# A GRU scan that shares TensorE with a mixture of experts: down units ahead of up units in each step

### What is the reference?

```python
def cell(h, x):                                   # 512 steps, one after the other
    gi = x @ W_ih + b_ih
    gh = h @ W_hh + b_hh                          # [4, 512] @ [512, 1536]
    r = sigmoid(i_r + h_r); z = sigmoid(i_z + h_z)
    n = tanh(i_n + r * h_n)
    return (1.0 - z) * n + z * h

def _mlp(x, w1, w2, w3):                          # x: the states, 2048 rows of 512
    a = x @ w1.T; b = x @ w3.T
    return (silu(a) * b) @ w2.T

y = _mlp(xf, sw1, sw2, sw3)                       # shared, 704 hidden
for e in range(16):                               # experts, 352 hidden each
    y += _mlp(xf, w1[e], w2[e], w3[e]) * dw[:, e:e+1]
x = x + y
```

### What does the change do?

In the step loop of TensorE, `take(ups, ...)` moves behind the two calls that take down units. The number of units of each kind in each step stays, and so does every other engine's program.

```diff
                     for p in weigh_at[i]:
                         weigh(f, p)
-                    take(ups, UPS[i] - (UPS[i - 1] if i else 0))
                     if i < len(LEFT) and f >= 1:
                         take(downs, LEFT[i])
                     if i >= EXPERTS:
                         take(downs, DOWNS[i] - DOWNS[i - 1])
+                    take(ups, UPS[i] - (UPS[i - 1] if i else 0))
             f = NBLK - 1
             logits(f)
```

### Where does the old version spend its time?

One profiled execution on the slowest core, in us unless ns is written; L12 is line 12 of the kernel. 1 busy time (PEld: TensorE's weight loads), 2 busy tenths in 40 slices (PEclk: granted clock), 3 DMA queues, 4 the chain that ended last, 5 costly groups with the idle time before them and its releaser, 6 DMA issues.

```text
span 2843.5 us, 158391 instructions
## 1 busy us (share of the span) xinstructions
PE 2648.8 (93%) x69058; PEld 1965.4 (69%) x69058; DVE 1974.1 (69%) x7087; ACT 1039.1 (37%) x3509; POOL 1165.2 (41%) x2955
## 2 busy tenths in 40 slices
PE   5589898997799999999999999999999999999999
PEld 2234343443355578888888888888888888888888
DVE  3766757575166687777778777787877877777722
ACT  3363625435122233333333333333333333333333
POOL 0532212203122245545545554454545455455444
PEclk9599999999899999999999999999999999999999
DMA  3201001020500023223323332322332232233254
GB/s 145 96 2 32 20 19 29 5 43 9 112 4 4 4 82 110 87 86 112 89 82 95 105 90 86 108 89 82 95 110 88 89 108 87 78 99 89 82 147 134
DMA packets 186198, 215.62 MB, mean 76 GB/s; under 512 B 76448, under 2 KB 127904, under 8 KB 184224
## 3 DMA queue, kind: packets, MB, share of 16 engines
q1 hardware_dynamic: 184352, 201.29, 23.9%
q10 hardware_dynamic: 1152, 4.19, 0.4%
HBM read 188.65 MB, written 16.78 MB: 72 GB/s over the span
## 4 chain that ended last, share of the span: by engine, by line
PE 62%; DVE 6%; issue 2%; POOL 1%; ACT 1%; DMA 1%; DVEq 0%; SPq 0%; POOLq 0%; ACTq 0%
PE ps L1051 26%; PE ps L1076 23%; PE ps L1091 11%; PE ps L1065 2%; DVE turn_n L931 1%; DVE turn L934 1%; DVE npre L937 1%; DVE fresh L944 1%; ACT cand L846 1%; DVE hcur L949 1%; DVE hcur L946 1%; POOL hidf L774 1%; DMA w<-in_w 1%; DMA gi<-gi_scratch 0%; DVE h L947 0%
## 5 line engine op out<-in xcount | busy, mean ns | idle before, releaser
L1051 PE MATMUL ps<-whh,hcur 128*32 128x128 f16 x49152 | 793.2, 220 | 59.8 <-DVE hcur L949 28.9
L1051 PEld LDWEIGHTS ps<-whh,hcur 128*32 128x32 f16 x49152 | 697.2, 97 | 200.1 <-DVE hcur L949 163.0
L1076 PE MATMUL ps<-hb,w 128*128 128x256 f16 x6400 | 784.9, 274 | 2.9 <-issue 2.0
L1076 PEld LDWEIGHTS ps<-hb,w 128*128 128x128 bf16 x6400 | 604.3, 98 | 98.0 <-DMA w<-in_w 1.4
L766 POOL COPY hb<-hcur 128x32 f16<-128x32 f16 x512 | 169.8, 332 | 665.3 <-DVE hcur L949 665.3
L839 ACT ACTIVATE r<-ur 128x16 f32<-128x16 f32 x512 | 110.6, 216 | 888.2 <-DVE ur L925 888.2
L1091 PE MATMUL ps<-hid,w 128*128 128x256 f16 x3200 | 428.4, 273 | 2.5 <-POOL hid L786 1.8
L1091 PEld LDWEIGHTS ps<-hid,w 128*128 128x128 bf16 x3200 | 312.4, 98 | 42.5 <-issue 5.2
L774 POOL TENSOR_TENSOR hidf<-up 128x256 f32<-128x256 f32 x400 | 291.7, 729 | 98.9 <-POOL hid L786 51.4
L786 POOL TENSOR_TENSOR hid<-hidf,hid 128x256 f16<-128x256 f32 x400 | 269.0, 673 | 62.4 <-ACT hid L835 62.4
L922 DVE STREAM_TRANSPOSE turn<-ps 128x128 f32<-128x128 f32 x512 | 161.7, 316 | 171.5 <-PE ps L1051 161.8
(11 more groups left out here) (137 smaller groups left out, 3288.3 us busy)
## 6 DMA issues: line engine op xcount, KB each, us to landing
w<-in_w SPq DMA_DIRECT2D x400, 256.0 KB, 2.7
w<-in_w SPq DMA_DIRECT2D x400, 128.0 KB, 2.7
gi_scratch<-stage SPq DMA_DIRECT2D x48, 256.0 KB, 2.6
gi<-gi_scratch SPq DMA_DIRECT2D x7, 1536.0 KB, 8.2
x2T<-in_xT SPq DMA_DIRECT2D x4, 1024.0 KB, 7.4
out<-xo ACTq DMA_DIRECT2D x8, 512.0 KB, 4.5
stage<-in_W_hh SPq DMA_DIRECT2D x1, 3072.0 KB, 11.0
x2T<-in_W_ih SPq DMA_DIRECT2D x1, 3072.0 KB, 11.7
```

Of the source, the lines that this page charges most:

```text
L1051: mm = pe.matmul(ps[j * COLS:(j + 1) * COLS, bank, 0:P], hcur[:, k], whh[:, s, k, at:at + P], start=(k + s == 0), stop=(k == KT - 1 and s ...
L1076: mm = pe.matmul(ps[:, UB[u], w * TOK:(w + 1) * TOK], w13[:, u, w, k], hb[:, f % 2, s, k].rearrange("p b t -> p (b t)"), start=(w + k + s ...
```

### How fast was the old version?

| | |
|---|---|
| median of 3 runs | 2842.96 us (2837.81 to 2844.52) |
| profiled execution | 2845.31 us, span 2843.5 us |
| PE busy | 2648.8 us (93%) |
| PEld busy | 1965.4 us (69%) |
| DVE busy | 1974.1 us (69%) |
| ACT busy | 1039.1 us (37%) |
| POOL busy | 1165.2 us (41%) |
| scan matmuls (L1051) | 793.2 us, x49152 |
| up matmuls (L1076) | 784.9 us, x6400 |
| down matmuls (L1091) | 428.4 us, x3200 |
| DMA w<-in_w, 256 KB and 128 KB, x400 each | 2.7 us from issue to landing |

### What did the forecast say?

The prediction took the scan's recurrence to bound each step, TensorE nearly full beside it. Late sigmoids added 1.6 us a block, 11 us over 7 blocks, with the tail untouched, against 2843 us before: 2855 us, range 2842 to 2870.

### Did it help?

Slower: a run takes 0.69% more time than it did.

The kernel with the down units first takes 2859.95 us (median of 4 runs, 2857.79 to 2863.44), the kernel before 2841.02 us in the same comparison (4 runs, 2837.81 to 2844.52). The ratio is 1.0069, 95% interval 1.0052 to 1.0086: 0.69% slower, about 19 us. The profiled execution took 2861.25 us, its span is 2859.4 us (2843.5 before). The trace of the kernel before is of an execution that took 2845.31 us, longer than the four timed here, so the two traces lie 15.9 us apart and not 19.

A forecast was written before the change was run, and what follows sets the result against it.

The forecast's parts named there:

- The step is bounded by the recurrence: In a 64-step scan block, the scan's weight loads wait for VectorE's state, about 295 steps of 3.74 us, 0.24 us each.
- TensorE's order matters only through who waits for an up unit: TensorE's work must fit but is unchanged; down units going first make `up_done` 0.4 to 0.9 us later after the scan.
- The sigmoid comes late: `sg` waits for `up_done`; two VectorE products behind it stand ahead of the next scan's transposes, delaying the whole chain.
- 0.3 us of delay is free: `sg` may be 0.3 us late: its chunk may end with a step's 7th or 8th unit; the 10th costs about 0.5.
- 1.6 us a block, 11 us in all: Cost of late chunks: nothing in a block's first third, mean 0.11 us a step at its end; 11 us over 7 blocks.
- Late `sg`: The sigmoid delayed by waiting for up units, holding up VectorE's queue; forecast at 11 us over 7 blocks.
- The strongest other side: Late chunks mostly end early enough, 0.3 us of slack absorbs them, time stays at 2843 us; within 0.3%: chance 0.30.

### Why was the prediction right in direction and size, and where its reason fell short?

The main cause of the 19 us is one that the prediction did not name: with the up units last, a chunk of them ends near the end of a step, so the loads of new weights that this releases are issued around the start of the next scan. The 16 KB packets that bring TensorE its instructions then start later (median 1.64 us instead of 1.35 after a fixed place in TensorE's program), and a scan, which takes 192 instructions in 1.35 us, runs dry. Scans whose loads took over 1.45 us rose from 40 to 88 in the profiled executions. With the loads issued at a fixed time at the end of a scan, the two orders differ by 5.8 us (2826.7 and 2832.5 us), and scans over 1.45 us are 5 and 4; so some 13 of the 19 us go through the time of the loads. And with the order of before, moving the loads from the end of a scan to its start cost 29 us (ratios 0.9973 and 1.0076).

Point by point:

- *The step is bounded by the recurrence, and TensorE's order matters only through who waits for an up unit.* The first half held: the state released the scan's loads 284 times in 1500 to 2600 us after, 283 before. The second half failed in one word, "who". The prediction took the sigmoid for the one that waits. SyncE's queue waits too: it issues the next weights when the chunk ends. The issue of the next weights stood in the timeline that was read, and was used only to date the end of the chunk.
- *The sigmoid comes late, holds up VectorE's two products, and these hold up the transposes of the next scan.* Right, and seen in the timeline: in step 57 of the last scanned block `sg` starts 2.49 us after the end of the scan's loads instead of 1.52, and the transpose of r 1.19 us after the next scan's start instead of 0.68.
- *0.3 us of delay is free, a chunk that ends with the 10th unit of a step costs about 0.5 us.* The slack was sized well: where a gated chunk ends with the 8th unit (steps 41, 46, 51, 56, 61) the transpose of r in the step behind came at most 0.08 us later, and these steps cost nothing. The 10th unit costs 0.38 us a time (8.0 us over 21 steps) and not 0.5, because the transpose of n gave up some of its distance: in steps 53 and 58 it stood 0.89 us behind that of r before and 0.75 after.
- *1.6 us a block, 11 us in all.* This is the term that was mis-sized, and its working does not come out either: a cost that rises evenly from nothing at a third of the block to 0.11 us a step at its end makes 2.3 us a block, 16 us in all; 1.6 us needs it to begin near the middle. With the down units first in steps 52, 57 and 62 alone, the only ones in which a gated chunk ends with its step, the kernel lost 4.5 us (ratio 1.0016, 1.0005 to 1.0027); with the up units first again in these three, the changed kernel gained 6.8. With the loads at the end of a scan, 5.8 us lie between the two orders. Late `sg` is 4.5 to 7 us. The estimate spread a smooth cost over the later part of a block, where the schedule has three steps, and left out that the step after a held-up one can be shorter (-0.8 us in steps 54 and 59).
- *2855 us, range 2842 to 2870.* Measured 2860. That the forecast was near is in good part luck: a term that was too large by about 5 us stood in for one of 13 us that was missing, two errors of opposite sign and not a sum that held. With the loads held in one place the other order costs 5.8 us.
- *The strongest other side, that the slack takes all the late chunks in and the time stays at 2843 us.* It takes in all but 21 of them (three steps in each of seven blocks), and even without those 21 the kernel was 12 to 13 us slower than before.

What stays open: that the packets start later when the loads move is measured; that they wait behind the weights in the DMA engines is read from one place in time (a packet starts as the weights' packets end) and from the response to moving the loads. The loads were not taken away altogether, and what asks for a packet, and when, the trace does not show. The stalls vary from one execution to the next, and by the intervals of the ratios the split of 13 and 6 us is good to some 5 us either way; the traces of the two orders split it as 8 us in the three steps and 10 us in all others.

### What carries over to other kernels?

When the order of work on one engine changes, list everybody who waits on its semaphores, the queues that issue transfers included, and ask at what moment of the period their transfers will now fly. Where a stretch consumes many short instructions (here 142 a microsecond), keep large transfers away from the stretch ahead of its fetch: a load that is timed by the consumer's schedule, with enough buffers to allow it, was worth 8 us here even against the kernel before (ratio 0.9973). A forecast that sums one mechanism should be checked against the rows that are idle for no shown reason; "issue" 24 times in 1500 to 2600 us was there to be read.

### What did the runs show of the hardware that was not expected?

- TensorE can run out of instructions in straight code. Its instructions come in packets of 16 KB, 256 instructions, of 0.9 to 1.4 us each (median 1.08 us before, 1.01 after), and in these stalls it goes on 1.2 to 1.6 us after a packet's end. The scans over 1.45 us of seven blocks cost 24.3 us in the kernel before, 9.0 us in the one with loads at the scan's end.
- Weights that were issued within 0.5 us behind the start of a scan in the changed kernel: behind 36 of these 116 loads the next scan took over 1.45 us (of all 448 scans 88 did). Issued 2 to 2.5 us ahead of a scan, with the order of before: the scan that followed did so for none of 329 loads.
- A packet that starts late is what marks a stall: with the start over 1.75 us after TensorE took the instruction 287 ahead of the crossing, 75 of 131 crossings stalled in the changed kernel; within 1.5 us, 1 of 131.
